# Input blocks of a normalisation phase loaded one round earlier, with the rounding scratch moved out of the load buffer

## What was changed

The load of block b+1 is issued ahead of hA(b), and the load of block 0 ahead of the loop; before, hA(b) issued the load of its own block. The first rounding step of the quantisation writes its f32 result into the scratch of the squaring, and no longer into the x buffer of its block.

```diff
--- before.py
+++ after.py
@@ -499,11 +499,13 @@
             self.dbg_bufs.get("xn_tm")
         invrow_toks = []
 
+        def load(b):
+            self.dma(xt[b % 2], self.x_d[s, b * 128:b * 128 + 128, :])
+
         def hA(b):
             par = b % 2
             c = cells[par]
             xtb, xnb_ = xt[par], xn[par]
-            self.dma(xtb, self.x_d[s, b * 128:b * 128 + 128, :])
             self.op("dve", lambda: nc.vector.reduce_sum(
                 c["mean"].ap, xtb.ap, axis=AX.X), reads=[xtb],
                 writes=[c["mean"]])
@@ -557,11 +559,11 @@
                 self.invsx_all.ap[:, b:b + 1], c["clip"].ap, 1.0 / 127.0,
                 None, ALU.mult), reads=[c["clip"]], writes=[self.invsx_all])
             self.op("dve", lambda: nc.vector.tensor_scalar(
-                xtb.ap, xnb_.ap, c["sx"].ap, C_RND, ALU.mult, ALU.add),
-                reads=[xnb_, c["sx"]], writes=[xtb])
+                xsq_sh.ap, xnb_.ap, c["sx"].ap, C_RND, ALU.mult, ALU.add),
+                reads=[xnb_, c["sx"]], writes=[xsq_sh])
             self.op("dve", lambda ui_ap=ui_ap: nc.vector.tensor_scalar(
-                ui_ap, xtb.ap, C_RND, None, ALU.subtract),
-                reads=[xtb], writes=[z2])
+                ui_ap, xsq_sh.ap, C_RND, None, ALU.subtract),
+                reads=[xsq_sh], writes=[z2])
             self.op("act", lambda ui_ap=ui_ap, par=par: nc.scalar.copy(
                 xqb[par].ap, ui_ap), reads=[z2], writes=[xqb[par]])
             self.op("act", lambda par=par: nc.scalar.copy(
@@ -610,7 +612,10 @@
                 self.dma(self.invrow_sp[:, t0:t0 + 128], rstage[par].ap,
                          reads=(rstage[par],)))
 
+        load(0)
         for b in range(NB):
+            if b + 1 < NB:
+                load(b + 1)
             hA(b)
             if b >= 1:
                 hB(b - 1)
```

## What the kernel has to compute

```python
def _layernorm(x, axis=-1, eps=1e-5):
    m = jnp.mean(x, axis=axis, keepdims=True)
    v = jnp.var(x, axis=axis, keepdims=True)
    return (x - m) / jnp.sqrt(v + eps)

def act_quant(x):
    scale = 127.0 / jnp.clip(jnp.max(jnp.abs(x), axis=-1, keepdims=True), 1e-05)
    return jnp.clip(jnp.round(x * scale), -128, 127) / scale
...
xn = _layernorm(x, axis=-1)
x = x + _L0_attn_ref(xn, ...) + _L0_ffn_ref(xn, ...)      # x: (16, 2048, 1024) f32
```

## Where the time went without the edit

| | before |
|---|---|
| time, median of 3 | 4514.65 us (4514.08 to 4521.66) |
| time of the profiled execution | 4522.27 us |
| its span, slowest core (core 4) | 4520.7 us |
| spans of the 8 cores | 4486.4 to 4520.7 us |
| busy in the span: PE, DVE, ACT | 2173.0, 2069.7, 1206.4 us |

### One profiled run, no edit

How to read it: one execution, slowest core, us unless ns; L and a number is a source line. 1 busy time by engine, 2 the same in 40 slices (tenths; PEclk the granted TensorE clock), 3 DMA queues, 4 the chain that set the end, 5 groups by cost and what they waited for, 6 DMA issues and landing times.

```text
span 4520.7 us, 46888 instructions; the slowest of 8 cores (4486.4 to 4520.7 us)
## 1 busy us (share of the span) xinstructions
PE 2173.0 (48%) x12052; PEld 1188.0 (26%) x12052; DVE 2069.7 (46%) x3660; ACT 1206.4 (27%) x1901; POOL 12.8 (0%) x132
## 2 busy tenths in 40 slices
PE   0000213776722655666655014776722566565755
PEld 0000112444721222222222012445711222221212
DVE  2223555223334165748484333233333174848483
ACT  2321211111012033425251342110022052525251
POOL 0000000000000000000000000000000000000000
PEclk9999995886555888988888556886555898888988
DMA  3334575110010312121303211110010303031303
GB/s 106 98 105 145 168 268 138 36 36 12 1 40 1 100 31 65 69 75 59 101 33 91 65 49 53 32 34 7 5 35 7 116 9 101 33 101 38 105 31 107
DMA packets 212932, 305.82 MB, mean 68 GB/s; under 512 B 109596, under 2 KB 126142, under 8 KB 210376
## 3 DMA queue, kind: packets, MB, share of 16 engines
q1 hardware_dynamic: 73544, 197.94, 13.4%
q10 hardware_dynamic: 139136, 104.88, 8.3%
HBM read 244.02 MB, written 58.76 MB: 67 GB/s over the span
## 4 chain that ended last, share of the span: by engine, by line
PE 29%; DVE 27%; DMA 21%; issue 14%; ACT 6%; DVEq 1%; ACTq 1%; SPq 0%; POOL 0%; POOLq 0%
DMA mix<-w2t_sp 8%; PE pb L1484 6%; PE pb L737 6%; PE pb L974 5%; DVE scr L1375 4%; DVE scr L1327 4%; PE pb L766 3%; DMA h<-w 2%; PE pb L1193 2%; DMA h<-wo_sp 2%; DMA wkqv_sp<-h 2%; DVE scr L1402 1%; DMA h<-q_sp 1%; PE pb L444 1%; DVEq L105 1%
## 5 line engine op out<-in xcount | busy, mean ns | idle before, releaser
L1319 PE MATMUL pb<-mix,w1t 128*128 128x512 bf16 x2048 | 533.3, 412 | 300.2 <-DVE scr L1327 284.4
L1484 PE MATMUL pb<-mix,h 128*128 128x512 bf16 x2048 | 506.3, 396 | 243.0 <-DMA mix<-w2t_sp 171.7
L1319 PEld LDWEIGHTS pb<-mix,w1t 128*128 128x128 bf16 x2048 | 198.3, 103 | 634.8 <-issue 474.9
L1484 PEld LDWEIGHTS pb<-mix,h 128*128 128x128 bf16 x2048 | 204.8, 100 | 542.9 <-issue 383.9
L1362 ACT ACTIVATE scr<-scr,sml 128x512 f32<-128x512 f32 x256 | 208.1, 813 | 511.1 <-DVE scr L1356 306.1
L737 PE MATMUL pb<-mix,h 128*128 128x512 bf16 x1024 | 262.9, 424 | 138.6 <-DMA h<-wkqv_sp 115.2
L1471 ACT CAST h<-scr 128x512 bf16<-128x512 int16 x256 | 147.1, 615 | 558.7 <-PE pb L1484 438.8
L602 PE MATMUL pb<-idf_sb,sml 128*1 128x128 f32 x32 | 11.9, 371 | 515.6 <-ACT scr L595 261.9
L1468 DVE TENSOR_SCALAR scr<-scr 128x512 int16<-128x512 f32 x256 | 109.3, 427 | 316.8 <-ACT h L1471 293.3
L974 PE MATMUL pb<-h 128*128 128x64 f32 x960 | 213.7, 422 | 49.1 <-DVE h L999 22.1
L974 PEld LDWEIGHTS pb<-h 128*128 128x128 f32 x960 | 207.6, 331 | 59.7 <-issue 59.7
(11 more groups left out here) (202 smaller groups left out, 2902.8 us busy)
## 6 DMA issues: line engine op xcount, KB each, us to landing
h<-w SPq DMA_DIRECT2D x64, 512.0 KB, 3.6
h<-w SPq DMA_DIRECT2D x16, 2048.0 KB
mix<-w2t_sp SPq DMA_DIRECT2D x128, 256.0 KB, 2.6
mix<-w2t_sp ACTq DMA_DIRECT2D x128, 256.0 KB, 2.7
h<-wo_sp ACTq DMA_DIRECT2D x64, 256.0 KB, 2.9
h<-x SPq DMA_DIRECT2D x32, 512.0 KB, 4.1
out<-mix SPq DMA_DIRECT2D x32, 512.0 KB, 2.9
scr<-x SPq DMA_DIRECT2D x16, 512.0 KB, 4.9
```

Of the source, the lines that this page charges most:

```text
L1319: nc.tensor.matmul(psm.ap[:, 0:TT], self.w1t.ap[:, kc * DH + hc * 128: kc * DH + hc * 128 + 128], xq_b.ap[:, kc * TT:(kc + 1) * TT], start ...
L1484: ps_o=ps_o, wb=wb: nc.tensor.matmul(ps_o.ap, h2q[:, hc * 1024 + tb * 128: hc * 1024 + tb * 128 + 128], wb.ap[:, half * 512:half * 512 + 512],
```

## Forecast, written ahead of the run

It took phase A's second pass as a serial chain through ScalarE and VectorE with each x load exposed; about 58 us there and about 2 us in the first pass gave 4514.65 - 60 = 4455 us, between 4440 and 4472 us.

## Measured

Run time went down by 1.3%.

| | before | after |
|---|---|---|
| time, median | 4514.89 us | 4456.79 us |
| lowest to highest | 4513.03 to 4528.56 us, 10 runs | 4450.12 to 4497.67 us, 9 runs |
| time of the profiled execution | 4522.27 us | 4456.79 us |
| its span, slowest core | 4520.7 us | 4455.2 us |
| median span of the cores, die 0 and die 1 | 4498.3, 4500.2 us | 4439.5, 4436.7 us |

The ratio is 0.9872 (95% interval 0.9848 to 0.9895): faster by 1.28%, about 58 us. The two rows at the bottom are read from SyncE's timeline of every core in the two profiled executions. In the execution of 4497.67 us one die ran at a lower granted clock than the other (0.77 against 0.79).

The account below looks back on a forecast made before the run.

Parts of the forecast that it names:

- The exposed load: Second pass of phase A: the x load is the exposed part of every period; 56.9 us of ScalarE's waits can go.
- The pass: Second pass of phase A, one serial chain per block with nothing to overlap it: the change gives about 58 us.
- The share of VectorE's row sum: Second pass: VectorE's row sum moves off the chain, about 0.2 us in each of 14 blocks, 3 us.
- a semaphore that remains: Second pass: the semaphore that remains costs about 0.1 us a block, 1.4 us.
- The reason given for the early load: Second pass: a load has some 11.5 us for about 4 us needed, because the rounding no longer uses the x buffer.
- The first pass: Phase A beside the weight preparation: at most 0.1 to 0.5 us a round goes, for a few rounds, about 2 us.
- No new wait from the shared scratch: Phase A: the scratch brings no new wait, as ScalarE's casts, needing the rounding's result, already precede the next squaring.
- The lower clock that might have eaten the gain: Later matmul stages: a lower granted clock could eat the 60 us, ending at about 4525 us; chance of slower 0.02.
- The sum: Whole kernel: about 58 us from the second pass and about 2 us from the first, 4514.65 - 60 = 4455 us.

## Review

### Why the prediction was right

The main cause of the measured 58 us is that the x loads of the second, unoverlapped pass of phase A stood in SyncE's queue behind a small row store that had to wait for the end of ScalarE's round; issued ahead of that store, they run beside the round. Moving that store to ScalarE's queue alone, with loads and scratch as before, took the pass from 256.6 to 202.7 us; issuing the load ahead of the store alone took it to 195.3 us; moving the scratch alone left it at 255.4 us (these three on another chip than the first figure); both parts of the change took it to 193.7 us.

Four more lines of the round that starts at 2589.70 us in the trace before, core 4, on which the points below rest:

```profile
2590.66 0.19 ACT L510 ACTIVATION_READ_ACCUMULATOR scr<-scr 128x1 f32 x1
...
2591.36 0.21 DVE L516 TENSOR_SCALAR sml<-sml 128x1 f32<-128x1 f32 x1
...
2595.55 0.69 DVE L562 TENSOR_SCALAR sml<-invbc 128x1024 int16<-128x1024 f32 x1
...
2601.54 0.25 SPq L162 DMA_DIRECT2D invrow_sp<-sml  x1
```

- **The exposed load, right.** The prediction held that the load of a block was the exposed part of every round of the second pass, since it went out when the earlier round had ended: 56.9 us of ScalarE's idle time over 14 blocks (1.4 us for the third block, 4.0 to 4.8 us for each of the 13 others). After the change ScalarE waits for x once, for the first block. The round that the prediction read, 16.5 us, was one of the longest; the median of the rounds fell from 15.9 to 11.3 us, where its terms give about 11.6 (11.7, less 0.2, plus 0.1).
- **The pass, right but undersized by 5 us.** It forecast 58 us for the second pass and 62.9 were measured (256.6 to 193.7). Two terms were off. The share of VectorE's row sum was put at 0.2 us a block; from the squaring's accumulator read to the variance it was 0.70 us (2590.66 to 2591.36) and is 0.36 (2575.01 to 2575.37), so 0.34. And 0.1 us a block was charged for a semaphore that remains; in the kernel after no such gap is left, the next squaring starts 0.09 us before the last copy of the round has ended (2585.33 against 2585.42). Together some 0.3 us a block, over 13 or 14 blocks 4 us.
- **The reason given for the early load, right for the lead, wrong as the source of the gain.** It said that a load has some 11.5 us for the about 4 us that it needs, *because the rounding no longer uses the x buffer*. The freed buffer does give the lead: the load is issued 10.4 us ahead of its squaring (2574.95 to 2585.33), and 4.9 us ahead when it is moved ahead of the store with the rounding left in the x buffer. But the gain does not come from it. With the rounding moved to the scratch and the load left in place the pass stayed at 255.4 us; with the rounding left in the x buffer and the load moved it fell to 195.3 us. The buffer came free at 2596.24 us of the trace before, 5.7 us ahead of the load's issue at 2601.94 us, so the trace showed it. The freed buffer was worth the 1.6 us between 195.3 and 193.7, in the round of the third block, whose load has no row store ahead of it.
- **The first pass, wrong by 2 us.** The prediction saw that the squaring there stands behind the issue of the second weight store on ScalarE, and still expected 0.1 to 0.5 us in a few rounds. The first pass ended at 391.3 us against 390.2 us, medians of 8 cores (387 to 394 us over the cores). The squaring stood 0.58 us behind the end of VectorE's weight scaling before and after: the x load was only the last of several waits to end, and behind it stood that issue. It ended 0.1 us ahead of the squaring before (287.75 against 287.85 us, from the line below) and after (288.98 against 289.08). A wait that is put down to one releaser is worth the distance to the next, here nothing.

```profile
282.29 5.46 ACTq L162 DMA_DIRECT2D wo_sp<-h  x2
```

- **No new wait from the shared scratch, right.** No wait of ScalarE in the pass has grown by more than 0.1 us. VectorE's second rounding step, the last to read the scratch, ends at 2580.24 us and the next squaring, which writes it, starts at 2585.33 us.
- **The lower clock that might have eaten the gain, not seen.** The stretch behind the second pass was granted 0.78, against 0.77 before.
- **The sum, right, its closeness in part luck.** 58 us and 2 us were forecast for the two passes, and 63 us and nothing were measured, so two errors of opposite sign met. The total fell by 58 us. In the two profiled executions the first pass, the stages between the passes and those behind the second were each 1 to 2 us longer after (medians of 8 cores: 1.1, 1.2 and 1.8 us), which takes 62.9 us to about 59; whether that is more than the scatter of single executions is not shown. The slowest core's span fell by 65.5 us (4520.7 to 4455.2), but the profiled execution before was 7 us above its median. The interval of the ratio covers 47 to 69 us.

The Trainium skill, "DMA: Bandwidth & Descriptors", section "Anatomy of one DMA — SWDGE (gpsimd) path", says that any wait for a semaphore happens on the issuing sequencer before dispatch. That section follows a transfer issued by GpSimd; for this one, issued by SyncE, the trace agrees: the load of the kernel before goes out 0.40 us behind a row store (2601.54 to 2601.94 us) that waited for ScalarE, though its own buffer had been free for 5.7 us.

### What to carry to other kernels

Read for each load when its buffer came free and when it was issued. Where those lie apart, what stands ahead of it in its queue may hold it (here by 5.7 us), and a small store that waits for the end of the round, as here, is the first thing to look for: put the load ahead of it, or the store on another queue, and count the cost of that issue where the other queue's engine is the bottleneck (0.5 us a block here). Freeing its buffer earlier is the second step: here it was worth 1.6 us of 62.9.

### What the runs showed that was not expected

In the run that kept the rounding in the x buffer and only moved the load, to behind the rounding and ahead of the row store, the first pass too became shorter: it ended at 381.8 us, against 390.2 us before and 391.3 us with the full change, where the load goes out right behind the second weight load. The chip is not the reason: the two other runs on it, with the loads placed as before in the first pass, ended theirs at 389.9 us (scratch moved) and 390.5 us (row store on ScalarE's queue). In that pass the weight conversions alternate with the blocks. The waits of DVE in it, 0 to 370 us, core 3 of the kernel with the full change and then of that with only the load moved (total us, times, longest us):

```profile
DVE h L328 <- DMA wkqv_sp<-h: 81.2, 13, 7.4
...
DVE h L328 <- DMA h<-Wk: 10.3, 2, 9.2
```

```profile
DVE h L328 <- DMA wkqv_sp<-h: 65.2, 13, 6.7
...
DVE h L328 <- DMA h<-Wk: 15.9, 3, 9.6
```

VectorE's scaling waits 16.0 us less for the store of the weight before it, and 5.6 us more for a weight load, 10.4 us less in sum. Over the 8 cores all waits of that scaling come to 222.5 to 226.8 us with the full change and to 213.1 to 218.0 us with only the load moved. The two timelines, full change (core 0) and only the load moved (core 6), show one such round:

```profile
184.85 0.69 DVE L328 TENSOR_SCALAR h<-h 128x1024 bf16<-128x1024 f32 x1 [10.05 <-DMA h<-Wv]
...
186.10 0.38 SPq L162 DMA_DIRECT2D invbc<-x  x1
191.91 0.69 DVE L328 TENSOR_SCALAR h<-h 128x1024 bf16<-128x1024 f32 x1 [6.36 <-DMA wkqv_sp<-h]
```

```profile
171.00 0.33 SPq L162 DMA_DIRECT2D scr<-x  x1
...
180.99 0.69 DVE L328 TENSOR_SCALAR h<-h 128x1024 bf16<-128x1024 f32 x1 [10.07 <-DMA h<-Wv]
...
186.97 0.69 DVE L328 TENSOR_SCALAR h<-h 128x1024 bf16<-128x1024 f32 x1 [5.29 <-DMA wkqv_sp<-h]
```

Where an x load goes out beside the weight store, the next scaling starts 7.06 us behind the last one, and 5.98 us where the x load went out 10 us earlier, ahead of the weight loads. That the x load slows the store down is the likely reading; no run isolates it, and the two kernels were timed on different chips, so whether moving the load alone beats the full change is open (ratios of 0.9817 and 0.9872 to the kernel before, with intervals that overlap). The Trainium skill, "DMA: Bandwidth & Descriptors", section "Issuing engines are not separate DMA queues", says that transfers started by ScalarE, SyncE or GpSimd run on the same 16 DMA engines and interleave. The 1.1 us of this round would fit that, with the store issued by ScalarE and the load by SyncE, but they do not show it.
